# Self-attention: statistics and Newton steps of x1 as fifteen pieces between VectorE's large instructions, over five units

### What does this kernel compute?

```python
def _layernorm(x, axis=-1, eps=1e-05):
    m = jnp.mean(x, axis=axis, keepdims=True)
    v = jnp.var(x, axis=axis, keepdims=True)
    return (x - m) / jnp.sqrt(v + eps)

# self-attention, 16 heads; q and k each with a latent and a rotary part
scores = jnp.einsum('bthd,bshd->bhts', q, k) * scale
scores = jnp.where(causal[None, None], scores, jnp.finfo(scores.dtype).min)
probs = jax.nn.softmax(scores, axis=-1)
out = jnp.einsum('bhts,bshd->bthd', probs, v).reshape(b, t, H * D)
...
x = x + _L0_attn_ref(_layernorm(x, axis=-1), ...)          # x1
x = x + _L0_xattn_ref(_layernorm(x, axis=-1), ctx_2048, ...)  # reads x1 and its layernorm
```

### What does the change do?

The two stages `stats_x1` and `newton_x1` become fifteen stages. They keep the instructions and their order among themselves, and each stands at one of four places in VectorE's list: behind the maxima, behind the additions, behind the reciprocal, or behind the split of the mixed values. The pieces of one group fall into five successive steps; ScalarE's normalisation of x1 moves two steps later.

```diff
@@ -1311,6 +1311,8 @@
         NORM_OUT = RESIDUAL + 2
         BODY = 2 * PAIRS
         END = PAIRS - 1
+        LN = NORM_OUT + END
+        assert NEWTON_STEPS == 3
 
         class Step:
 
@@ -1358,7 +1360,7 @@
             run(0, 0, BODY, BODY)
             with eng.Fori(1, BATCH // NB // 2) as q:
                 run(q, -BODY, BODY, BODY)
-            run(BATCH // NB * PAIRS, -BODY, 0, NORM_OUT + 2 + PAIRS)
+            run(BATCH // NB * PAIRS, -BODY, 0, NORM_OUT + 4 + PAIRS)
 
         def by_seq(ap):
             return ap.rearrange("p (b t) -> p b t", t=POS)
@@ -1596,7 +1598,7 @@
 
             steps(act, [(exps, SCORES, 1), (project, PROJECT, 1), (mix, MIX, 1), (turn_x, TURN_X, PAIRS), (latent, LATENT, PAIRS), (turn_p, TURN_P, 1),
                         (latent_tokens, LATENT, PAIRS), (latent_again, LATENT + 1, PAIRS),
-                        (norm_x, NORM, PAIRS), (norm_x1, NORM_OUT + 2 + END, PAIRS)])
+                        (norm_x, NORM, PAIRS), (norm_x1, LN + 4, PAIRS)])
 
         @block.gpsimd
         def _(pool):
@@ -1680,16 +1682,68 @@
                 at.group("res_loaded", u, 16)
                 dve.tensor_tensor(x1_sb[:], o_ps[:], x_res[:], ALU.add).then_inc(S["x1_ready"], 1)
 
-            def stats_x1(at, u):
+            def ln1_done(ins):
+                ins.then_inc(S["ln1_step"], 1)
+
+            def ln1_wait(at, u, n):
+                at.wait_part("ln1_step", u, LN_STEPS, n, PAIRS)
+
+            def stats_x1_first(at, u):
                 at.group("x1_ready", u)
-                stats_of(dve, stepper(at, u, "ln1_step", 0), x1_sb)
-
-            def newton_x1(at, u):
-                newton(dve, stepper(at, u, "ln1_step", 2))
+                for j in range(JT // 2):
+                    dve.bn_stats(stats[:, j, :], x1_sb[:, j, :])
+
+            def stats_x1_rest(at, u):
+                for j in range(JT // 2, JT - 1):
+                    dve.bn_stats(stats[:, j, :], x1_sb[:, j, :])
+                ln1_done(dve.bn_stats(stats[:, JT - 1, :], x1_sb[:, JT - 1, :]))
+
+            def mean_x1(at, u):
+                ln1_wait(at, u, 1)
+                hold(dve)
+                for j in range(JT - 1):
+                    dve.bn_aggr(mean_var[:, j, :], stats[:, j, :])
+                ln1_done(dve.bn_aggr(mean_var[:, JT - 1, :], stats[:, JT - 1, :]))
+
+            def var_x1(at, u):
+                ln1_wait(at, u, 2)
+                ln1_done(dve.tensor_scalar(var[:], mean_var[:, :, 1], EPS, None, ALU.add))
+
+            def halved(at, u):
+                ln1_wait(at, u, 3)
+                ln1_done(dve.tensor_scalar(rstd[:].bitcast(I32), var[:].bitcast(I32), 1, None, ALU.logical_shift_right))
+
+            def seeded(at, u):
+                ln1_wait(at, u, 4)
+                ln1_done(dve.tensor_scalar(rstd[:].bitcast(I32), rstd[:].bitcast(I32), -1.0, RSQRT_SEED, ALU.mult, ALU.add))
+
+            def newton_a(n):
+                def stage(at, u):
+                    ln1_wait(at, u, 5 + 3 * n)
+                    ln1_done(dve.scalar_tensor_tensor(scratch[:], rstd[:], -0.5, var[:], ALU.mult, ALU.mult))
+                return stage
+
+            def newton_b(n):
+                def stage(at, u):
+                    ln1_wait(at, u, 6 + 3 * n)
+                    ln1_done(dve.tensor_tensor(scratch[:], scratch[:], rstd[:], ALU.mult))
+                return stage
+
+            def newton_c(n):
+                def stage(at, u):
+                    ln1_wait(at, u, 7 + 3 * n)
+                    ln1_done(dve.scalar_tensor_tensor(rstd[:], scratch[:], 1.5, rstd[:], ALU.add, ALU.mult))
+                return stage
+
+            def shift_x1(at, u):
+                ln1_wait(at, u, LN_STEPS)
                 dve.scalar_tensor_tensor(shift1[:], mean_var[:, :, 0], -1.0, rstd[:], ALU.mult, ALU.mult).then_inc(S["ln1_ready"], 1)
 
-            steps(dve, [(maxima, SCORES, 1), (add, PROJECT + 1, 1), (sums, SCORES, 1), (stats_x1, NORM_OUT + END, PAIRS), (newton_x1, NORM_OUT + 1 + END, PAIRS),
-                        (rotate, PROJECT, 1), (mix, MIX, 1), (turn_x, TURN_X, PAIRS), (latent, LATENT, PAIRS), (residual, RESIDUAL + END, PAIRS)])
+            steps(dve, [(maxima, SCORES, 1), (halved, LN + 2, PAIRS), (newton_c(0), LN + 3, PAIRS), (newton_a(2), LN + 4, PAIRS),
+                        (add, PROJECT + 1, 1), (seeded, LN + 2, PAIRS), (newton_a(1), LN + 3, PAIRS), (newton_b(2), LN + 4, PAIRS),
+                        (sums, SCORES, 1), (stats_x1_first, LN, PAIRS), (mean_x1, LN + 1, PAIRS), (newton_a(0), LN + 2, PAIRS), (newton_b(1), LN + 3, PAIRS), (newton_c(2), LN + 4, PAIRS),
+                        (rotate, PROJECT, 1), (mix, MIX, 1),
+                        (stats_x1_rest, LN, PAIRS), (var_x1, LN + 1, PAIRS), (newton_b(0), LN + 2, PAIRS), (newton_c(1), LN + 3, PAIRS), (shift_x1, LN + 4, PAIRS), (turn_x, TURN_X, PAIRS), (latent, LATENT, PAIRS), (residual, RESIDUAL + END, PAIRS)])
 
 
 def attention_layout(inp):
```

### What did one profiled run look like?

The page is one execution under the profiler, slowest core; times in us unless marked ns, Lnnn a source line. Parts: engine busy times, 40 slices in busy tenths (PEclk is TensorE's granted clock), DMA queues, the critical chain, the costliest instruction groups (busy, mean ns, idle before and its releaser), DMA issues. The chain is left out here.

```text
span 1936.6 us, 50489 instructions
## 1 busy us (share of the span) xinstructions
PE 1570.6 (81%) x15118; PEld 1254.5 (65%) x15182; DVE 1422.2 (73%) x5231; ACT 1102.9 (57%) x3144; POOL 1113.3 (57%) x1696
## 2 busy tenths in 40 slices
PE   6689889889889858888888888856777489999980
PEld 3477777777777736555555555534566379999980
DVE  4688898887888747777777777747776377777764
ACT  2466767766767526766676676743333245555550
POOL 0366666666666525666666666635666346676660
PEclk9899999999999868999999999977988789999995
DMA  9100101101100110011001001014655657777769
GB/s 249 50 13 13 34 13 46 34 13 40 40 13 23 34 42 18 31 33 33 22 33 33 25 30 33 30 60 155 201 191 185 201 90 117 121 119 117 117 100 351
DMA packets 113053, 149.96 MB, mean 77 GB/s; under 512 B 12796, under 2 KB 99324, under 8 KB 112220
## 3 DMA queue, kind: packets, MB, share of 16 engines
q1 hardware_dynamic: 82204, 99.45, 17.1%
q0 software_dynamic: 28416, 40.46, 11.5%
q10 hardware_dynamic: 2304, 8.39, 1.1%
HBM read 84.14 MB, written 68.30 MB: 79 GB/s over the span
## 5 line engine op out<-in xcount | busy, mean ns | idle before, releaser
L2072 POOL TENSOR_SCALAR_AFFINE_SELECT probs<-probs 128x254 f32<-128x254 f32 (+1 forms) x1024 | 324.8, 353 | 228.7 <-ACT probs L2030 226.4
L2138 DVE CUSTOM_DVE_ANT_0 banded<-s_q,band_sb 128x192 f32<-128x192 f32 x1024 | 305.0, 354 | 119.6 <-PE s_q L1916 119.6
L877 POOL DMA_INDIRECT sum<-ring,pair_at x144 | 224.5, 1559 | 141.5 <-issue 76.2
L2030 ACT ACTIVATE probs<-s_k 128x384 f32<-128x384 f32 x512 | 223.1, 488 | 67.1 <-PE s_k L1921 58.2
L1566 ACT ACTIVATE prob<-s_ps,shift 128x64 f32<-128x64 f32 x512 | 152.3, 322 | 158.2 <-DVE shift L1667 157.6
L1605 POOL TENSOR_TENSOR prob_n<-prob,row_sum 128x512 f32<-128x512 f32 x64 | 66.9, 1045 | 191.9 <-DVE row_sum L1672 182.6
L1916 PE MATMUL s_q<-qk 32*128 32x192 f32 x1024 | 122.0, 315 | 68.0 <-DVE q L2144 49.1
L1916 PEld LDWEIGHTS s_q<-qk 32*128 32x128 f32 x1024 | 79.2, 187 | 137.7 <-DVE row_max L2138 85.9
L1661 DVE TENSOR_TENSOR q_both<-q_cos,q_turn 64x512 f32<-64x512 f32 x128 | 133.8, 1046 | 44.1 <-POOL q_turn L1617 40.3
L2026 ACT ACTIVATE qk<-qk_ps,one_row_sb 128x512 fp32r<-128x512 f32 x128 | 88.0, 687 | 90.4 <-PE qk_ps L1878 90.3
L1612 POOL TENSOR_TENSOR q_cos<-q_raw,cos 128x512 f32<-128x512 f32 x64 | 82.1, 1283 | 73.1 <-ACT q_raw L1555 71.7
(11 more groups left out here) (294 smaller groups left out, 5324.1 us busy)
## 6 DMA issues: line engine op xcount, KB each, us to landing
ring<-pair_rows SPq DMA_DIRECT2D x144, 132.5 KB
x_in<-x SPq DMA_DIRECT2D x16, 512.0 KB, 4.3
half<-sum SPq DMA_DIRECT2D x12, 512.0 KB, 15.8
half<-sum ACTq DMA_DIRECT2D x12, 512.0 KB, 16.6
w_stage<-w_experts SPq DMA_DIRECT2D x16, 352.0 KB, 4.8
x_res<-x SPq DMA_DIRECT2D x8, 512.0 KB, 3.8
x<-x_sb SPq DMA_DIRECT2D x8, 512.0 KB, 3.3
xn<-xn_sb SPq DMA_DIRECT2D x8, 512.0 KB, 2.9
```

The source lines that it names most:

```text
L877: pool.indirect_dma_start(sums[u % SUMS], bass.IndirectOffsetOnAxis(ap=pair_at[:, u % UNITS:u % UNITS + 1], axis=0), y[u % RING], None, co ...
L2030: act.activation(probs[u % 2][:, h, :], st_ps[h % 2][:, 0:2 * WINDOW], ACT.Exp, scale=X_SCALE).then_inc(S["prob_ready"], 1)
L2072: last = pool.affine_select(part, part, [[0, 2], [step, count]], ALU.is_ge, zero, base=least, channel_multiplier=-step)
L2138: last = dve.tensor_tensor_reduce(banded[h % 2][:, c], s_ps[h % 2][:, c], mask_in[:, c], scale=1.0, scalar=MASKED, op0=ALU.add, op1=ALU.ma ...
```

### How fast was the old version?

| | us |
|---|---|
| median of 3 runs | 1935.07 (1930.89 to 1935.45) |
| profiled execution, its own time | 1938.25 |
| its span in the profile | 1936.6 |
| VectorE busy, whole span | 1422.2 (73%) |
| TensorE matmul busy, whole span | 1570.6 (81%) |
| ScalarE busy, whole span | 1102.9 (57%) |
| GpSimd busy, whole span | 1113.3 (57%) |

### What did the forecast say?

VectorE was taken to bound the Newton unit only in part, TensorE and ScalarE the rest. About 1.8 us gained less 0.8 us for pieces, net 1.0 to 1.3 us in seven groups, about 8 us, gave 1927 us, range 1916 to 1938.

### What happened to the run time?

The edit hardly moved the run time (+0.28%).

The changed kernel takes 1939.89 us (median of 8 runs, 1935.84 to 1942.7), the kernel before 1935.0 us beside it (8 runs, 1930.39 to 1936.47). The ratio is 1.0028 with a 95% interval of 1.0015 to 1.0040: slower by about 5 us, where 1927 us had been forecast. The profiled execution took 1942.7 us, its span is 1941.0 us, 4.4 us longer than before. Counted in the diff, the two stages become sixteen pieces, not fifteen: six behind the maxima and the additions, five behind the reciprocal and five behind the split of the mixed values.

The account below looks back on a forecast made before the run.

Parts of the forecast that it names:

- 1.0 to 1.3 us: Self-attention stage: net gain claimed for each of seven groups after the cost of the pieces, about 8 us in all.
- 1.8 us in a group: Self-attention stage: gain claimed from removing the Newton run and moving the mean step, before the cost of the pieces.
- The later normalisation has two units to spare for its stores: ScalarE's later normalisation of x1: claimed to leave its stores two units of slack; no loss was put in for it.
- at most 1.0 us: Unit that held the Newton steps: without them the maxima on VectorE start at most 1.0 us earlier, after the score matmuls.
- should let that projection, and the latent matmuls behind it, start 0.8 us earlier: Statistics unit: moving the mean step from ahead of the first shuffle to a unit later claimed 0.8 us earlier TensorE work.
- 0.8 us a group: Cost of the pieces between the maxima and the next reciprocal: five of six estimated to show, 0.16 us each.
- seven groups: Groups that end while others run; each was to gain the same net 1.0 to 1.3 us, about 8 us together.
- It ends slower if three pieces in a group wait 1.21 us for GpSimd: Slower case: all the waiting reaches the next reciprocal, 13 us more, 1948 us; slower was given a chance of 0.14.

### Why was the prediction wrong?

The forecast was 1927 us, faster, and the kernel became 5 us slower. The main cause is TensorE's clock: behind a longer wait it fell to half in five groups of six, which cost 7.1 us, more than the 3.7 us that the pieces had gained in the full pipeline. Six unused matmuls put into that wait in each group kept the clock up, and the changed kernel took 1931.85 us instead of 1939.89. The second cause is a late load in the drain, 4.8 us: the residual input of the last group is loaded only when the normalised x1 of the group before has been stored, and the change moves that normalisation two units later. With that load issued early, and only the drain's loads, stores and waits altered for it, the kernel took 1937.08 us, 0.9999 of the kernel before. With both taken away it took 1926.96 us, 0.9960 (0.9946 to 0.9974).

That this is the 1927 us of the forecast is in part luck, since the terms are not those of the forecast: in the full pipeline a group gained 0.7 us and not 1.0 to 1.3 us, the last group gained more than one of the others, and in the profiled execution group 1 began 3.8 us earlier (157.73 instead of 161.57 us), ahead of the first piece.

- **TensorE's clock had no term in the sum: this step failed, and it is the largest.** The forecast let TensorE's work start earlier, 1.8 us in a group, and took its speed as given. The trace has a wait of 2.24 to 2.31 us ahead of the latent matmuls (1.34 to 1.39 us before), and in five groups of six matmuls of 0.63 us instead of 0.39 us behind it.
- **"The later normalisation has two units to spare for its stores" failed too.** It is true of the full pipeline, where a unit takes about 9 us: there the load was issued 11.8 us ahead of the addition that reads it (620.81 and 632.63 us). In the drain no projections and rotations are left to lengthen the units, and they pass in about 3 us: the shift of the seventh group was done at 676.07 us, its normalised x1 was stored from 678.36 us, the load was issued at 682.33 us, and the last addition, whose matmuls ended near 681.4 us, began at 686.18 us after 6.56 us of idle time. With the load issued as soon as the previous addition had read the buffer, the addition followed the last reciprocal by 9.41 us, as in the kernel before (9.42), instead of 14.18 us.
- **The Newton steps out of the latent unit: "at most 1.0 us".** The size was right, 12.1 to 11.1 us, but it showed in one group of six. In the others the unit was 12.46 to 12.69 us long, because the latent matmuls ran all or in the main at a granted clock of 0.50 (1.2 GHz). With six unused matmuls put into this wait the clock stayed at 1.00 and all six units took 11.08 to 11.14 us; the same matmuls in the kernel before left its latent units as they were and its time within the interval (0.9997, 0.9978 to 1.0016). The Trainium skill, "TensorE: Matmul & The Clock Gate", section "Part 1: The HAM clock gate (the "warmup" mystery)", says that the throttled state is the default and that activity releases it; the traces agree: the granted clock was 0.50 over the latent matmuls from 434.50 to 437.20 us, and 1.00 again from 437.80 us, behind them.
- **The statistics: "should let that projection, and the latent matmuls behind it, start 0.8 us earlier".** Half of it failed. The projection did start earlier, 4.49 us ahead of the next reciprocal instead of 3.61 us. The latent matmuls did not: they began 1.88 us behind that reciprocal, before 1.87 us. They wait for ScalarE, ScalarE's exponentials wait for the shift of the maxima, and the shift took 1.11 us instead of 0.23 us, since GpSimd's multiplication by the sines (k_turn) was still running (428.57 to 429.86 us, the shift ended at 429.88 us). GpSimd's five instructions of a unit run from one reciprocal on without a gap, and they ended 6.3 us behind it before as after, so the unit with the statistics stayed 9.10 us long. The earlier projection only lengthened TensorE's wait. With the four bn_stats and the mean step put back together into one unit the projection started 3.93 us ahead of the reciprocal, the wait was 1.7 us, the clock still fell in four groups of six, and the kernel took 1938.03 us, 1.0006 of the kernel before. What was not put back there is a wait of 0.25 us between the mean step and the first shuffle, which accounts for most of what the projection is still early.
- **The price of the pieces, "0.8 us a group", was too high.** Groups 1 to 6 took about 74.65 us before and 73.9 to 74.0 us with the clock held: 1.0 us won in the latent unit, about 0.3 us lost in the two behind it. The statistics gave nothing where 0.8 us was forecast. That is 0.6 to 0.7 us of gain in a group where 1.0 to 1.3 us was forecast.
- **The seventh of "seven groups" was worth more than the others.** The Newton steps of the seventh group fall into the last group's units, where there are no latent matmuls, and this group shortened by 3.7 us. Only 2.6 us of it belong to the interval that had held the Newton steps (11.53 to 8.94 us). The other 1.2 us lie in the last interval, 6.92 us before and 5.73 us after, and this was 5.02 us in the kernel before with the unused matmuls, with a granted clock of 1.00 there instead of 0.50 and 0.80 in its first 4 us, so they are not shown to come from the change.
- **"It ends slower if three pieces in a group wait 1.21 us for GpSimd"** named the wrong mechanism. Pieces did wait, up to 1.33 us, but mostly in time in which VectorE idled or the additions behind them would themselves have waited for GpSimd; what reached the reciprocals was the 0.3 us a group.

The sum as measured: +3.4 us in groups 1 to 6, -3.7 us in the last, +4.8 us behind it, together +4.5 us, and the span grew by 4.4 us. The +3.4 us are 7.1 us for the clock less 3.7 us that the pieces gained.

### What carries over to other kernels?

When a stage of a software pipeline is moved later by some steps, its slack has to be read in the drain and not only in the full pipeline, since steps there are short; every buffer whose reload hangs on that stage is a candidate, and one that is read long before it is released should be reloaded from its last read. When work is taken from one engine in a unit that TensorE shares, look at what TensorE will wait there: a gain of 1 us turned into a loss of 0.5 us because the longer wait halved the clock for the matmuls behind it. If the waits cannot be closed, a few unused matmuls in them are cheap and can be tried in one run.

### What did the runs show of the hardware?

The clock's fall is not a fixed function of one wait. Behind waits of 1.34 to 1.39 us it fell in none of the six groups, behind 1.69 to 1.73 us in four, behind 2.23 to 2.31 us in five of six in the changed kernel and in four of six with the last load issued early, and behind 0.82 to 0.91 us, with extra matmuls ahead of them, in none. Where it fell, it did so in some groups before the first latent matmul and in others up to 1 us into them.

A short VectorE instruction with its operands in SBUF took mostly 0.15 to 0.17 us alone and up to 1.33 us behind a running GpSimd tensor_tensor, and it ended as that ended. In the self-attention stage of the changed kernel 79 of the 168 shifts and pieces of this kind took over 0.3 us, and all 79 ended within 0.06 us of the end of a GpSimd instruction; the 128 shuffles took 0.71 to 0.78 us whatever GpSimd did. In the changed kernel's statistics unit this kept the start of the exponentials where it had been, though VectorE came to the maxima 0.9 us earlier. The Trainium skill, "GPSIMD Engine Reference", section "1. Specifications", says that GpSimd's SBUF interfaces are shared with VectorE, with contention for instructions in a two-port mode or with two SBUF inputs; the traces agree for the Newton steps with two inputs (1.33 us against 0.16 us). The shift, with one input, waited as well (1.11 us against 0.17 us alone); whether it ran in a two-port mode no run here shows.
